# Second mixture of experts: tokens sorted by expert on the chip, one expert per tile; first attention: scores from row groups

## What was changed

First attention: q and k are loaded as they are stored, the four heads in four groups of 32 rows, high and low part beside each other, in place of copies stacked per head. A step now makes half of the queries of all four heads in four PSUM banks: 4 mask matmuls, then three rounds (high-high, high-low, low-high) of four matmuls of 32 rows, one per head. Exponentials still cover two banks each. The loads per batch go from nine to five.

Last phase: `experts` is replaced by `experts1`. A first pass over all tokens makes the hidden layer and the gate logits in the split form as before and picks the expert. Per segment of 16 tiles (2048 tokens), matmuls with a triangle and with ones count each token's place among those of its expert; a table says which expert each of 23 sorted tiles (16 + 7, padded) belongs to. GpSimd scatters the normalised rows to DRAM by indirect DMA, one per tile. A second pass reads 92 sorted tiles with a copy of the expert's weights (SBUF to SBUF, the expert from a register), transposes, makes the hidden layer again, gelu, and four fp32 matmuls for one expert; the result is stored, gathered back by indirect DMA, and added with its probability. The two passes are laid over each other in 100 quarters of a unit: the first in quarters 0 to 63, the second from quarter 36 to 99. The products with gate weights on VectorE and the sums over eight parts on GpSimd are gone. The first expert phase also writes zeros over the two new DRAM buffers.

```diff
--- before.py
+++ after.py
@@ -150,6 +150,8 @@
         self.grow = k.dram("gat_rows", [B, H * N], F32)
         self.gden = k.dram("gat_den", [2, H, N], F32)
         self.grec = k.dram("gat_rec", [2, H, N], F32)
+        self.sorted_x = k.dram("sorted_x", [SEGS * ROWS, D], F32)
+        self.sorted_y = k.dram("sorted_y", [SEGS * ROWS, D], F32)
 
...
-    LOADS = 4 + 4 + 1
+    LOADS = 4 + 1
...
-        self.pm = a.take([self.SLOTS, H, N])
+        self.pm = a.take([self.SLOTS, 2, H, N // 2])
...
-            self.q.append(a.take([H, N], F16))
-            self.keys.append(a.take([H, N], F16))
+            self.q.append(a.take([2, N], F16))
+            self.keys.append(a.take([2, N], F16))
             self.v.append(a.take([N]))
         self.loaded = [k.sem(f"a_loaded{u}") for u in range(2)]
 
     def load(self, sp, b, u, r):
 
         at = bass.ds(b, 1)
-        if r == H:
+        if r == 4:
             sp.dma_start(self.v[u], self.scr.v[at].rearrange("o p t -> (o p) t")).then_inc(self.loaded[u], 16)
-            return
-        for dst, j in ((self.q[u], r // 2), (self.keys[u], 2 + r % 2)):
-            sp.dma_start(dst[r * HS:(r + 1) * HS, :, :],
-                         self.scr.parts[at, j].rearrange("o (h d) t -> d (o h) t", h=H)).then_inc(self.loaded[u], 16)
+        else:
+            dst = (self.q, self.keys)[r // 2][u]
+            sp.dma_start(dst[:, r % 2, :], self.scr.parts[at, r].rearrange("o p t -> (o p) t")).then_inc(self.loaded[u], 16)
...
+    BANKS = (0, 1, 6, 7)
+
+    def weights(c, n):
+
+        return pm[:, c % SLOTS, n // 2, 2 * (n % 2):2 * (n % 2) + 2, :].rearrange("p h t -> p (h t)")
...
-            def scores(b, u, half_b, c, h):
-                pe.wait_ge(exp_done, 4 * (C * b + c) + h + 1)
-                for half in range(2):
-                    nc.tensor.matmul(k.ps[:, 6 * (h % 2) + half, :], k.ident16[:], halves(k.masks[:, c, :])[half],
+            def scores(b, u, half_b, c, half):
+                at = 4 * (C * b + c) + 2 * half
+                for h in range(H):
+                    if h % 2 == 0:
+                        pe.wait_ge(exp_done, at + h // 2 + 1)
+                    nc.tensor.matmul(k.ps[:, BANKS[h], :], k.ident16[:], halves(k.masks[:, c, :])[half],
                                      start=True, stop=False)
-                if c == 0 and h == 0:
+                if c == 0 and half == 0:
                     pe.wait_ge(loaded[u], 16 * LOADS * (half_b + 1))
-                for half in range(2):
-                    last = nc.tensor.matmul(k.ps[:, 6 * (h % 2) + half, :], buffers.keys[u][:, h, c * P:(c + 1) * P],
-                                            halves(buffers.q[u][:, h, :])[half], start=False, stop=True)
+                for n, (qp, kp) in enumerate(((0, 0), (0, 1), (1, 0))):
+                    for h in range(H):
+                        rows = slice(h * HS, (h + 1) * HS)
+                        last = nc.tensor.matmul(k.ps[:, BANKS[h], :], buffers.keys[u][rows, kp, c * P:(c + 1) * P],
+                                                halves(buffers.q[u][rows, qp, :])[half], start=False, stop=(n == 2))
                 last.then_inc(score_done, 1)
...
                     scores(b, u, half_b, c, 0)
-                    scores(b, u, half_b, c, 1)
                     if g := back(b, u, c, DEN_LAG):
                         denominators(*g)
-                    scores(b, u, half_b, c, 2)
-                    scores(b, u, half_b, c, 3)
+                    scores(b, u, half_b, c, 1)
                     if c == PROJECT_AT and not is_first(b):
...
-                    for h in range(H):
+                    for n in range(4):
                         g = C * b + c
-                        if h == 0:
+                        if n == 0:
                             act.wait_ge(pv_done, g + 1)
-                        act.wait_ge(score_done, 4 * g + h + 1)
-                        nc.scalar.activation(pm[:, c % SLOTS, h, :], k.bank2(6 * (h % 2)), ACT.Exp,
+                        if n % 2 == 0:
+                            act.wait_ge(score_done, 2 * g + n // 2 + 1)
+                        nc.scalar.activation(weights(c, n), k.bank2(BANKS[2 * (n % 2)]), ACT.Exp,
                                              scale=SCALE).then_inc(exp_done, 1)
-                        if h == 1 and (older := back(b, u, c, DEN_LAG)):
+                        if n == 1 and (older := back(b, u, c, DEN_LAG)):
                             copy_den(*older)
...
-class ExpertWeights:
...
-def experts(k, ex, out=None):
...
+            for rows in (scr.sorted_x, scr.sorted_y):
+                parts = rows.rearrange("(n p r) f -> n p (r f)", p=P, r=1024 // D)
+                for n in range(SEGS * ROWS // 1024):
+                    sp.dma_start(parts[n], zeros).then_inc(pads_stored, 16)
+            sp.wait_ge(pads_stored, 16 * 2 * (SEGS * ROWS // 1024))
...
+SEG_TILES = 16
+SEG = SEG_TILES * P
+SEGS = B * C // SEG_TILES
+SORTED = SEG_TILES + E - 1
+ROWS = (SORTED + 1) * P
...
+    T, G = 4, 8
+    UNITS, BATCHES = B * C // T, B
+    WS = 64.0
+    PASSES = ((0, 0), (0, 1), (1, 0))
+    SLOTS = 4
+    SEG_UNITS, SEG_BATCHES = SEG_TILES // T, SEG_TILES // G
...
+    FIRST = 4 * (SEG_UNITS + 2) + 12
+    QUARTERS = FIRST + 4 * SEG_UNITS * SEGS
...
+    def sorted_steps(quarter):
+
+        s, i = divmod(quarter - FIRST, 4 * SEG_UNITS)
+        if quarter < FIRST or s >= SEGS:
+            return []
+        n = SORTED + 2
+        return [(s, r - 1) for r in range(i * n // (4 * SEG_UNITS), (i + 1) * n // (4 * SEG_UNITS))]
+
+    def adds(quarter):
+
+        s, i = divmod(quarter - FIRST - 4 * SEG_UNITS - ADD_LAG, 4 * SEG_UNITS)
+        return [s * SEG_TILES + i] if s in range(SEGS - 1) else []
...
+            def load(s, r):
+                n = SORTED * s + r
+                slot = n % SLOTS
+                if r == 0:
+                    sp.wait_ge(table_step, TABLE_STEPS * (s + 1))
+                    sp.wait_ge(scattered[s % 2], 16 * SEG_TILES * (s // 2 + 1))
+                expert = sp.value_load(table[0:1, s, r:r + 1], min_val=0, max_val=E - 1)
+                if n >= SLOTS:
+                    sp.wait_ge(tile_turned, n - SLOTS + 1)
+                    sp.wait_ge(y_done, n - SLOTS + 1)
+                sp.dma_start(xb[:, slot, :], sorted_rows(scr.sorted_x, s, r)).then_inc(tile_loaded[slot], 16)
+                sp.dma_start(wb[:, slot, :], ex.wd[:, bass.ds(expert, 1), :].rearrange("p o c -> p (o c)")
+                             ).then_inc(tile_loaded[slot], 16)
+
+            def store(s, r):
+                n = SORTED * s + r
+                sp.wait_ge(y_done, n + 1)
+                sp.dma_start(sorted_rows(scr.sorted_y, s, r), yb[:, n % SLOTS, :]).then_inc(yb_stored[n % 2], 16)
...
+            LAG = 3
+            for s in range(SEGS):
+                for r in range(SORTED + LAG):
+                    if r < SORTED:
+                        load(s, r)
+                    if r >= LAG:
+                        store(s, r - LAG)
+                if s >= 2:
+                    finish(s - 2)
...
+            def scatter(g):
+                pool.wait_ge(place_step, PLACE_STEPS * (g + 1))
+                for i in range(G):
+                    i_t = G * g + i
+                    nc.gpsimd.indirect_dma_start(
+                        out=scr.sorted_x, out_offset=bass.IndirectOffsetOnAxis(ap=place_i[:, i_t:i_t + 1], axis=0),
+                        in_=xn[:, g % 4, i, :], in_offset=None).then_inc(scattered[g // SEG_BATCHES % 2], 16)
+
+            def gather(b):
+                for parity in range(2):
+                    pool.wait_ge(yb_stored[parity], 16 * len(range(parity, SORTED * (b // SEG_BATCHES + 1), 2)))
+                for i in range(G):
+                    i_t = G * b + i
+                    if i_t >= G:
+                        pool.wait_ge(added, i_t - G + 1)
+                    nc.gpsimd.indirect_dma_start(
+                        out=back[:, i_t % G, :], out_offset=None, in_=scr.sorted_y,
+                        in_offset=bass.IndirectOffsetOnAxis(ap=place_i[:, i_t:i_t + 1], axis=0)).then_inc(gathered[i_t // T % 2], 16)
+
+            for s in range(SEGS):
+                for g in range(SEG_BATCHES * s, SEG_BATCHES * (s + 1)):
+                    if g + 3 < BATCHES:
+                        power(g + 3)
+                    scatter(g)
+                    if s >= 2:
+                        gather(g - 2 * SEG_BATCHES)
+            for g in range((SEGS - 2) * SEG_BATCHES, BATCHES):
+                gather(g)
...
+            def hidden(m, j):
+                c = K * m + j
+                if j == 0:
+                    pe.wait_ge(xlo_done, m + 1)
+                if c >= 2:
+                    pe.wait_ge(gelu_done, 2 * (c - 1))
+                for n, (wp, xp) in enumerate(PASSES):
+                    last = nc.tensor.matmul(k.ps[:, H_BANKS[c % 2], :], w1[:, wp, j * P:(j + 1) * P], xT[:, m % 2, xp, :],
```

(149 more changed lines are left out.)

684 lines of the change are left out of this document (342 added, 342 removed).

## The computation

```python
# layer 1: attention in 4 heads of 32, softmax within each chunk of 128 keys
scores = jnp.einsum('bhnd,bhjcd->bhnjc', q, kc) / jnp.sqrt(Dh)
scores = jnp.clip(scores, -10.0, 10.0)
scores = jnp.where(mask == 0, -10.0, scores)
attn = jax.nn.softmax(scores, axis=-1)
ctx = jnp.einsum('bhnjc,bhjcd->bhnd', attn, vc)
...
# layer 4: 8 experts, one per token; C = 128, HID = 512, 8192 tokens
H = jax.nn.gelu(xf @ W1 + b1, approximate=False)
probs = jax.nn.softmax(H @ Wg + bg, axis=-1)
assign = jnp.argmax(probs, axis=-1)
for e in range(8):
    y = H @ Wd[e] + bd[e]
    out = out + jnp.where((assign == e)[:, None], probs[:, e:e + 1] * y, 0.0)
```

## Where the time went without the edit

| | before |
|---|---|
| time, median of 3 | 1971.56 us (1970.6 to 1971.67) |
| span of the profiled execution | 1968.9 us (its own time 1970.68 us) |
| TensorE matmuls busy | 1680.7 us (85%) |
| VectorE busy | 1493.7 us (76%) |
| ScalarE busy | 770.2 us (39%) |
| GpSimd busy | 537.6 us (27%) |

### Profiler output for the unedited kernel

The page is one execution under the profiler, slowest core; times in us unless marked ns, Lnnn a source line. Parts: engine busy times, 40 slices in busy tenths (PEclk is TensorE's granted clock), DMA queues, the critical chain, the costliest instruction groups (busy, mean ns, idle before and its releaser), DMA issues. The chain is left out here.

```text
span 1968.9 us, 34259 instructions
## 1 busy us (share of the span) xinstructions
PE 1680.7 (85%) x12566; PEld 794.5 (40%) x12628; DVE 1493.7 (76%) x2677; ACT 770.2 (39%) x1065; POOL 537.6 (27%) x616
## 2 busy tenths in 40 slices
PE   5659999999997599999995767777773699999998
PEld 3423333333332266666664622222221244444443
DVE  6536776877777788888885679999994577777775
ACT  2546665666663344445542600010001333333331
POOL 3420000000000045555545100000022155555554
PEclk9979999999998799999997579999997699999999
DMA  8663554445433000000001612232202000000000
GB/s 267 250 159 91 130 137 119 115 120 140 126 103 123 23 1 1 1 2 2 2 2 49 266 52 78 78 121 100 78 21 72 0 12 11 11 11 11 11 5 17
DMA packets 88444, 143.55 MB, mean 73 GB/s; under 512 B 31648, under 2 KB 54880, under 8 KB 86784
## 3 DMA queue, kind: packets, MB, share of 16 engines
q1 hardware_dynamic: 87744, 141.34, 23.7%
q10 hardware_dynamic: 576, 0.53, 0.1%
HBM read 107.22 MB, written 34.60 MB: 72 GB/s over the span
## 5 line engine op out<-in xcount | busy, mean ns | idle before, releaser
L1461 PE MATMUL ps<-arena 128*128 128x512 f16 x1536 | 345.8, 381 | 0.0
L1235 DVE SCALAR_TENSOR_TENSOR arena<-arena,masks 128x1024 f32<-128x1024 f32 x256 | 318.5, 1316 | 5.9 <-PEq L1187 5.3
L648 ACT ACTIVATE arena<-ps 128x1024 f32<-128x1024 f32 x256 | 249.1, 1026 | 145.7 <-PE ps L574 145.5
L1204 PE MATMUL ps<-arena 128*32 128x512 f32 x2048 | 242.8, 618 | 73.7 <-DVE arena L1235 73.7
L667 DVE TENSOR_SCALAR arena<-arena 128x1024 f32<-128x1024 f32 x256 | 169.7, 677 | 99.7 <-ACT arena L648 98.9
L1461 PEld LDWEIGHTS ps<-arena 128*128 128x128 f16 x1536 | 150.7, 98 | 179.8 <-issue 3.2
L1881 ACT ACTIVATE arena<-ps 128x512 f16<-128x512 f32 x256 | 152.2, 596 | 172.2 <-PE ps L1811 170.4
L1847 PEld LDWEIGHTS ps<-arena 128*128 128x128 f16 x3072 | 191.1, 98 | 60.0 <-DVE arena L1986 5.0
L1986 DVE SCALAR_TENSOR_TENSOR arena<-ps,arena 128x512 f16<-128x512 f32 x256 | 172.7, 686 | 55.4 <-ACT arena L1881 54.6
L1811 PE MATMUL ps<-arena 128*128 128x512 f16 x768 | 208.4, 382 | 6.4 <-DVE arena L1986 6.3
L1847 PE MATMUL ps<-arena 128*128 128x128 f16 x3072 | 210.9, 219 | 1.4 <-DVE arena L1986 0.7
(11 more groups left out here) (196 smaller groups left out, 2012.8 us busy)
## 6 DMA issues: line engine op xcount, KB each, us to landing
arena<-rec_rows SPq DMA_DIRECT2D x256, 128.0 KB, 2.7
arena<-qk_parts SPq DMA_DIRECT2D x64, 256.0 KB, 4.0
arena<-gat_rows SPq DMA_DIRECT2D x8, 2048.0 KB, 7.2
qk_parts<-arena SPq DMA_DIRECT2D x8, 1024.0 KB, 4.4
gat_values<-arena SPq DMA_DIRECT2D x16, 512.0 KB, 2.7
arena<-gat_values SPq DMA_DIRECT2D x16, 512.0 KB, 8.4
x_res<-x SPq DMA_DIRECT2D x8, 512.0 KB, 7.4
arena<-adj SPq DMA_DIRECT2D x8, 512.0 KB, 8.5
```

Of the source, the lines that this page charges most:

```text
L648: nc.scalar.activation(pm[:, c % SLOTS, h, :], k.bank2(6 * (h % 2)), ACT.Exp, scale=SCALE).then_inc(exp_done, 1)
L1204: last = nc.tensor.matmul(k.ps[h * HS:(h + 1) * HS, 4 * u + bank + half, :], w[:, u, c * P + h * HS:c * P + (h + 1) * HS], halves(pm[:, 4 ...
L1235: nc.vector.scalar_tensor_tensor(out=pm[:, 4 * (c % 2) + h, :], in0=rows[:, u, h, :], scalar=small[:, u, c * H + h:c * H + h + 1], in1=edg ...
L1461: last = nc.tensor.matmul(k.bank2(bank)[:, at_col:at_col + n], h[:, u, hp, j, i * P:(i + 1) * P], w2[:, wp, j, piece * n:(piece + 1) * n], ...
```

## Measured

Slower: a run takes 3.4% more time than it did.

| | before | after |
|---|---|---|
| time, median | 1971.62 us (1970.6 to 1979.96) | 2039.57 us (2033.91 to 2051.69) |
| ratio, 95% interval | | 1.0345 (1.03 to 1.039) |
| span of the profiled execution | 1968.9 us | 2032.1 us (its own time 2033.91 us) |
| TensorE matmuls busy | 1680.7 us | 1572.4 us |

The account below looks back on a forecast made before the run. TensorE bounded the old last phase, about 445 us; the new one sums 80, 157, 190, 12, 35 and 16 us to 490, 45 more. With 15 us less in the first attention, it predicted 1998 us, range 1915 to 2070.

Parts of the forecast that it names:

- 45 us lost in the last phase: Last phase: its parts sum to 490 us, 45 us more than the about 445 us before.
- 15 us won in the first attention: First attention: saved score matmuls, less part given back by mode changes, make 15 us less.
- the mechanism of the second pass: Sorted tiles alone: the ring of four slots, not TensorE's about 2.1 us a tile, sets the pace, 3.5 us each.
- the price of the first pass alone: Last phase, first 36 quarters without outputs to cover them: some 2.2 us each by ScalarE, about 80 us.
- The ring's pace: Tiles alone: landing plus table read 4.7 us and work 2.4 us give two tiles, 3.5 us each, 190 us.
- a late scatter: Second pass of the last phase: a scatter that comes late adds some 12 us.
- The quarters that both passes share: Last phase, 28 quarters with 44 sorted tiles beside the first pass: 5.6 us each, 157 us.
- the last gathers: End of the last phase: 24 gathers one by one, about 35 us.
- the start: Start of the last phase, one term of its 490 us: 16 us.
- two score matmuls saved per chunk: First attention, 64 chunks: six rounds of four replace 8 score matmuls, saving two of 0.21 to 0.3 us if row groups overlap.
- The way out that was named: Whole kernel: about 1910 us if loads landed early enough for 2.1 us tiles and little tail showed; faster had chance 0.33.
- The table read on SyncE's way: Ring of the sorted tiles: the table read counts with the landing, together about 4.7 us a turn.

Follow-up runs that it names:

- feeding, start and ranking mended: Against the kernel before: the change with eight slots, stores from ScalarE's queue, second pass from quarter 28 not 36, ranking in f16; 1921.59 us, ratio 0.9766.

## Review

### Why the prediction was right in its direction and too small

The change made the kernel slower by 68 us (1971.6 to 2039.6 us, ratio 1.0345); the forecast time, 1998 us, was 26 us above before. (Its parts, 45 us lost in the last phase and 15 us won in the first attention, make 30.) The direction was right, and so was the mechanism of the second pass; the step that failed is the price of the first pass alone, and the gain of the first attention came from another place than forecast.

**The main cause of the outcome: the second pass waits for its own feeding.** TensorE's work in the last phase fell by 96 us (410 to 314 us), and its waiting rose by 168 us (38 to 206 us); 119 us of that stood ahead of the transposes of the sorted tiles. The tiles go through a ring of four buffers: one is fetched only after the output four back is ready, and all of it, store, table read and two loads, goes through SyncE one after the other. With eight buffers the time fell to 1987.2 us (ratio 1.0101), and with eight buffers and the stores issued from ScalarE on four semaphores to 1943.7 us (0.9878), 1.2% faster than before. So 4.7%, 92 us, hung on how the tiles are fetched and their results stored, and not on the second pass's arithmetic, nor on the bytes: the DMA engines moved 138 GB/s in the slow form and 208 in the fast one. How the last 44 us divide between the other issuing queue and the two more semaphores was not tested.

**The ring's pace was foreseen and right.** Forecast were 3.5 us a tile, 190 us for the stretch of tiles alone and 12 us for a late scatter, 202 us together. Measured were 202 us, with a tile every 3.4 us in the median, and one wait of 17.0 us at the last segment, whose scatter stands behind the gathers in GpSimd's queue. That the sum agrees to the microsecond is luck in part: the prediction put 48 tiles and about 52 steps there, and 52 steps of 3.5 us make 182 us and not 190; the trace has 52 tiles. The quarters that both passes share were forecast at 157 us and took 158, the last gathers at 35 us and took 39, with one gather every 1.25 us; the start was forecast at 16 us and took 12.

**The step that failed, a mis-sized term: the first pass alone.** The prediction gave 36 quarters of the hidden layer and logits, without expert outputs beside them, 2.2 us each from ScalarE's durations, 80 us. They took 109 us, 3.0 us each; these 29 us more than cover the 27 us by which the loss of the phase was larger than forecast (72 against 45). ScalarE's load was priced about right (72 us busy in the 117 us up to the first sorted tile), but it was not the bound. Three things had been left out.

- The ranking matmuls. Each fp32 one is recorded as two, with a weight load each. In f16, with half the records, 28 quarters took 68.5 us; in fp32 they took 79.0 to 79.7 us in four kernels. That is 11 of the some 18 us by which 28 quarters were over 2.2 us each.
- The wait of these matmuls for VectorE's gate steps, which they meet in TensorE's program order: 19.1 us in the 117 us. It stayed with f16 (15.4 us in 82), and no run removed it.
- TensorE's clock. It was granted 0.63 in the 117 us, between its two levels of 1.2 and 2.4 GHz, after a start in which it had been busy for 3.2 of 12 us, at 0.50. With useless matmuls added the clock was granted 0.85, and the 36 quarters took 115 us; since the added matmuls were busy for 41.6 us in the same chain, what the clock costs by itself was not settled.

**The first attention: the number nearly right, the reason only half.** Forecast were 15 us from two score matmuls saved per chunk, less what mode changes take. Alone the new attention gave 1957.0 us, ratio 0.9948 (5 to 15 us less). In the matmuls themselves the saving is there: masks and scores of half a chunk took 1.73 us in place of 1.83, and 128 halves make 13 us. One matmul of 0.21 us less goes into each half, and one more change between full, row-group and column-group matmuls takes about 0.1 us of it back (four masks take 0.97 us to the next group and the three rounds 0.76 us, where four and three steps of 0.21 us are 0.84 and 0.63). But the stage took 489 us, as before (487): TensorE waited more, for one thing for the reciprocals' round trip ahead of the values (11.3 us against 1.6 us in the stage). The gain that the time shows lies ahead of the stage, which starts at 119 us in place of 129, and the prediction had no such term. For two batches ten loads are queued there in place of eighteen, with half the bytes of q and k; the last of them lands at 110.8 us and not 123.0 us, and the store of the edge table behind them in the same queue was waited for 5.9 us and not 17.4 us. The run with the new attention alone shows the same 119 us and 5.9 us. The Trainium skill, "TensorEngine Tiling (Array Packing)", section "Key Properties", says that different tiles can work in parallel but that a change of tiling mode drains the engine. The trace agrees with the first, for twelve row-group matmuls stand in a record of 0.83 us, as three full ones do (0.81 us), and the 0.13 us at each change fits the second.

**The way out that was named** was about 1910 us if loads landed early enough that a tile ran at TensorE's 2.1 us and little of the tail showed. With feeding, start and ranking mended the kernel took 1921.6 us (ratio 0.9766). That it is so near is luck in part: with the feeding alone mended it was 1943.7 us, a tile took 1.73 us at full clock and not 2.1, and the tail stayed at 39 us. The table read on SyncE's way was rightly counted. The Trainium skill, "DMA: Bandwidth & Descriptors", section "Latency and other measured facts", gives a tensor load a floor of about 600 ns. The trace does not bear that out: the record of the read is 0.28 us long in the median, the next instruction starts 0.31 us after its start, and only the whole step from its start to the issue of the tile's first load takes 0.63 us.

### What to carry to other kernels

- When work is cut to an eighth per token but goes through a loop of small pieces fetched on demand, price one turn of the loop (the result ready, the issue of every DMA, table reads, landing, work) and divide by how many pieces are under way. Here two pieces per turn of 6.4 us made 3.2 us each, for work of 1.73 us at full clock. More slots alone brought 48 us and left one queue issuing without a pause in the middle of a segment, at 2.6 us a piece; a second issuing queue, with more semaphores for the stores, brought 44 us more.
- A pass that had run in the shadow of heavy matmuls has to be priced again when it stands alone: by its chain between engines at the clock it is granted there, not by its busiest engine, and with every small matmul in it. Here the ranking in f16 in place of fp32 gave 11 us over 28 quarters.
- Count a saved matmul only after the mode changes it brings, and look at what the engine waits for next: here 13 us less of matmuls did not shorten the stage.
- When an experiment shortens a stretch, compare up to the same instruction of the program. Windows cut at the first sorted tile (94 and 82 us) held 11 and 13 us of the other pass's start.

### What the runs showed of the hardware

- With eight slots, SyncE's issue of a tile's two loads (64 KB and 320 KB) and one table read took 1.68 us back to back, and with a 64 KB store 2.6 us, while the DMA engines were at 48% of their time in that stretch. The table read took 0.27 us behind a load and 0.59 us right behind a store (medians).
- An indirect DMA of 128 rows of 512 bytes keeps GpSimd busy for 0.94 us, and the next starts 1.25 us after it; 24 of them, with little other work, made most of a 39 us tail.
- Three rounds of four row-group matmuls (32 rows, 512 columns, four PSUM banks) stand in a record of 0.83 us, the length of three full ones (0.81 us) and not of twelve.
- The same ranking matmuls of up to 56 columns took 9.3 us in 42 records in fp32 and 1.2 us in 21 records in f16.
